# Placing ScalarE's one-hot quads and the order of a scan beat in a graph attention layer

## The edit

ScalarE's `hot` now makes one quad of one-hots at a call. Of the next group's four quads, the first is made between the third and fourth copy of transposed one-hots of this beat, the second and third at the old place, and the fourth in the next beat, behind the first two copies. In a scan beat TensorE sends the tips behind the first `total` instead of the second, the other totals move later, and VectorE's `sums` go with them: the second between the pass across the chunks and the scan back, the third behind the scan back, the fourth behind the scores. The edge data is turned through banks 0 and 1, those of the transposed one-hots, instead of 4 and 5, those of the totals; so its transposes wait for the one-hots' copies, and the next beat's first transposes wait until the edge data has been filled in.

```diff
--- before.py
+++ after.py
@@ -788,21 +788,30 @@
                     j = (b.j - 1) % DG
                     nc.scalar.copy(aT[:, P * j:P * (j + 1)], bank[3][:, 2 * P:3 * P]).then_inc(a_ready, 1)
 
-                def hot(g):
-
-                    if g == 0:
+                def hot(g, q):
+
+                    if not 0 <= g < ALLG:
+                        return
+                    if g == 0 and q == 0:
                         act.wait_ge(nrel_ready, 1)
-                    if g == GROUPS:
+                    if g == GROUPS and q == 0:
                         act.wait_ge(nrel_ready, 2)
-                    for q in range(QUADS):
-                        if g >= 2:
-                            act.wait_ge(agg_psum[QUAD - 1], QUADS * (g - 2) + q + 1)
-                        for s in range(QUAD * q, QUAD * (q + 1)):
-                            last = nc.scalar.activation(O[:, g % 2, s, :], iota, ACT.Abs, bias=nrel[:, G * g + s:G * g + s + 1])
-                        last.then_inc(abs_done, 1)
-                        act.wait_ge(abs_done, QUADS * g + q + 1)
-                        here = O[:, g % 2, QUAD * q:QUAD * (q + 1), :]
-                        nc.scalar.activation(here, here, ACT.Relu, bias=1.0, scale=-1.0).then_inc(O_ready, 1)
+                    if g >= 2:
+                        act.wait_ge(agg_psum[QUAD - 1], QUADS * (g - 2) + q + 1)
+                    for s in range(QUAD * q, QUAD * (q + 1)):
+                        last = nc.scalar.activation(O[:, g % 2, s, :], iota, ACT.Abs, bias=nrel[:, G * g + s:G * g + s + 1])
+                    last.then_inc(abs_done, 1)
+                    act.wait_ge(abs_done, QUADS * g + q + 1)
+                    here = O[:, g % 2, QUAD * q:QUAD * (q + 1), :]
+                    nc.scalar.activation(here, here, ACT.Relu, bias=1.0, scale=-1.0).then_inc(O_ready, 1)
+
+                def keep_turned(b, q):
+                    if not b.starts:
+                        return
+                    act.wait_ge(OT_psum, QUADS * b.a + q + 1)
+                    if b.a or q > 1:
+                        act.wait_ge(spread_done, QUADS * b.a + q - 1)
+                    nc.scalar.copy(OT[:, q % 2, :, :], bank[q % 2][:, :].rearrange("p (s e) -> p s e", s=QUAD)).then_inc(OT_ready, 1)
 
                 def beat(b):
                     if b.scores:
@@ -814,16 +823,16 @@
                         nc.scalar.copy(efT[:, :, :], bank[3][:, 0:2 * P].rearrange("p (a e) -> p a e", a=2)).then_inc(efT_ready, 1)
                     if b.scores and b.scans:
                         take_scores(b)
-                    if b.starts:
-                        for q in range(QUADS):
-                            act.wait_ge(OT_psum, QUADS * b.a + q + 1)
-                            if b.a or q > 1:
-                                act.wait_ge(spread_done, QUADS * b.a + q - 1)
-                            nc.scalar.copy(OT[:, q % 2, :, :], bank[q % 2][:, :].rearrange("p (s e) -> p s e", s=QUAD)).then_inc(OT_ready, 1)
+                    keep_turned(b, 0)
+                    keep_turned(b, 1)
+                    hot(b.a, 3)
+                    keep_turned(b, 2)
+                    hot(b.a + 1, 0)
+                    keep_turned(b, 3)
                     if b.scores and not b.scans:
                         take_scores(b)
-                    if 0 <= b.a + 1 < ALLG:
-                        hot(b.a + 1)
+                    hot(b.a + 1, 1)
+                    hot(b.a + 1, 2)
                     if b.starts:
                         if b.residual:
                             gathered(act, b.a)
@@ -1061,7 +1070,7 @@
                             for u in range(w):
                                 row = meta[:, 2 * t + u if d < DOMAINS else DG, :, :]
                                 last = v.tensor_copy(row.rearrange("p c (w h) -> p w c h", w=2),
-                                                     bank[4 + t % 2][:, u * 2 * P:(u + 1) * 2 * P].rearrange("p (w c h) -> p w c h", w=2, c=CHUNKS))
+                                                     bank[t % 2][:, u * 2 * P:(u + 1) * 2 * P].rearrange("p (w c h) -> p w c h", w=2, c=CHUNKS))
                             last.then_inc(filled, 1)
                     dve.wait_ge(filled, FILLED(b.n))
 
@@ -1125,15 +1134,15 @@
                         link = linked(s_chain, SCAN_LINKS * (b.n - 1))
                         scan_inside(b, link)
                         sums(b.before, 0)
+                        scan_across(b, link)
                         sums(b.before, 1)
-                        scan_across(b, link)
+                        scan_back(b, link)
                         sums(b.before, 2)
-                        sums(b.before, 3)
-                        scan_back(b, link)
                         if ranks:
                             rank_bucket(b.bucket)
                         fill_edge_data(b)
                         scores(b)
+                        sums(b.before, 3)
                         if b.border:
                             border(b)
                     else:
@@ -1165,6 +1174,8 @@
                     if not b.starts:
                         return
                     pe.wait_ge(O_ready, QUADS * b.a + q + 1)
+                    if q == 0 and Beat(b.x - 1).scans:
+                        pe.wait_ge(filled, FILLED(Beat(b.x - 1).n))
                     if b.a or q > 1:
                         pe.wait_ge(OT_ready, QUADS * b.a + q - 1)
                     for u in range(QUAD):
@@ -1241,9 +1252,10 @@
                     pe.wait_ge(scanned, b.n)
                     for t in range(META_PARTS):
                         if 2 * t * P < b.length:
+                            pe.wait_ge(OT_ready, QUADS * b.a + 3 + t)
                             for u in range(min(2, b.length // P - 2 * t)):
                                 for w, a in enumerate((aT, amax)):
-                                    last = nc.tensor.transpose(bank[4 + t % 2][:, (2 * u + w) * P:(2 * u + w + 1) * P], a[:, (2 * t + u) * P:(2 * t + u + 1) * P], ident)
+                                    last = nc.tensor.transpose(bank[t % 2][:, (2 * u + w) * P:(2 * u + w + 1) * P], a[:, (2 * t + u) * P:(2 * t + u + 1) * P], ident)
                             last.then_inc(turned, 1)
 
                 def beat(b):
@@ -1251,20 +1263,20 @@
                     if b.scans:
                         products(b)
                         total(b, 0)
-                        total(b, 1)
                         tips_across(b)
                         turn(b, 0)
                         turn(b, 1)
                         spread(b, 0)
-                        total(b, 2)
+                        total(b, 1)
                         turn(b, 2)
                         spread(b, 1)
-                        total(b, 3)
                         carries_back(b)
+                        total(b, 2)
                         turn(b, 3)
                         spread(b, 2)
                         spread(b, 3)
                         turn_edge_data(b)
+                        total(b, 3)
                     else:
                         turn(b, 0)
                         turn(b, 1)
```

## The program it belongs to

```python
h  = (x @ W_node.T).reshape(n, H, D)          # H = 8 heads, D = 16
ef = (edge_attr_16 @ W_edge.T).reshape(-1, H, D)
score = s_node_src[src] + s_node_dst[dst] + einsum('ehd,hd->eh', ef, a_edge)
score = leaky_relu(score)
seg_max = maximum(segment_max(score, dst), 0.0)
exp_s = exp(score - seg_max[dst])
w   = exp_s / (segment_sum(exp_s, dst)[dst] + 1e-09)
msg = h[src] * w[:, :, None]
x   = layernorm(x + elu(segment_sum(msg, dst)))
x   = layernorm(x + second_layer(x, edge_attr_128, src, dst))
```

## Baseline

| what | value |
|---|---|
| time, median of 3 (lowest to highest) | 3603.36 us (3598.51 to 3614.43) |
| profiled execution: its time, its span | 3607.91 us, 3606.0 us |
| PE busy, whole span | 1925.3 us (53%) |
| DVE busy, whole span | 1959.8 us (54%) |
| ACT busy, whole span | 1021.7 us (28%) |
| POOL busy, whole span | 2424.4 us (67%) |
| first layer's one-hot transposes (L1171), first to last start | 185.0 to 1315.4 us |
| first layer's gathers (L780) | 784, 759.0 us busy, mean 968 ns, 307.5 us idle before them, of that 231.8 "issue" |
| ACT copies of transposed one-hots (L822) | 208, 117.9 us busy, 549.6 us idle before them, of that 542.2 for PE |

### One profiled run, no edit

The page is one execution under the profiler, slowest core; times in us unless marked ns, Lnnn a source line. Parts: engine busy times, 40 slices in busy tenths (PEclk is TensorE's granted clock), DMA queues, the critical chain, the costliest instruction groups (busy, mean ns, idle before and its releaser), DMA issues. The chain is left out here.

```text
span 3606.0 us, 51751 instructions
## 1 busy us (share of the span) xinstructions
PE 1925.3 (53%) x9969; PEld 1767.9 (49%) x9970; DVE 1959.8 (54%) x4937; ACT 1021.7 (28%) x2896; POOL 2424.4 (67%) x2502
## 2 busy tenths in 40 slices
PE   4177777777777761433334333322555555565652
PEld 3176777677777651322323222222555545555552
DVE  3966676766666565222222222223666766666675
ACT  0144444444444442000000000001333333333341
POOL 0777776766666301777777777777777777777772
PEclk8567666766666665666655666665877777767776
DMA  3333333333333105666656566565666565665653
GB/s 91 70 70 71 69 66 64 68 66 64 66 65 61 40 23 144 176 168 154 168 155 163 162 156 169 159 126 147 161 166 161 155 172 151 169 159 151 175 135 86
DMA packets 693439, 436.55 MB, mean 121 GB/s; under 512 B 187156, under 2 KB 651310, under 8 KB 693166
## 3 DMA queue, kind: packets, MB, share of 16 engines
q1 hardware_dynamic: 610578, 258.30, 30.4%
q0 software_dynamic: 79872, 173.96, 17.9%
q10 hardware_dynamic: 2716, 1.37, 0.1%
HBM read 355.41 MB, written 77.99 MB: 120 GB/s over the span
## 5 line engine op out<-in xcount | busy, mean ns | idle before, releaser
L780 POOL DMA_INDIRECT ring<-h_rows,src_idx x784 | 759.0, 968 | 307.5 <-issue 231.8
L1583 POOL DMA_INDIRECT rows_by_src<-cross,idx_s x784 | 759.3, 968 | 266.1 <-issue 229.5
L1767 POOL DMA_INDIRECT got_rows<-x_rows,src_idx x784 | 765.6, 976 | 244.5 <-issue 235.9
L1682 PE MATMUL bank<-acc_odd,OT_s 128*128 x1664 | 373.2, 392 | 681.2 <-issue 611.2
L1682 PEld LDWEIGHTS bank<-acc_odd,OT_s 128*128 128x128 f32 x1664 | 321.6, 274 | 732.9 <-issue 726.4
L1860 PE MATMUL bank<-got_rows,O_c 128*128 128x128 f32 x1664 | 352.8, 379 | 491.2 <-DVE got_rows L1835 467.5
L1860 PEld LDWEIGHTS bank<-got_rows,O_c 128*128 128x128 f32 x1664 | 307.5, 277 | 532.1 <-DVE got_rows L1835 463.4
L1825 DVE TENSOR_TENSOR acc<-acc,bank 128x128 f32 x1664 | 463.6, 287 | 179.7 <-issue 118.4
L1659 DVE TENSOR_TENSOR cross<-ea_s,bank 128x512 f32<-128x512 f32 x208 | 143.0, 688 | 740.4 <-DMA rows_by_src<-cross,idx_s 696.7
L1779 ACT ACTIVATE OS_c<-const,nrel_c 128x128 f32<-128x128 f32 x832 | 263.3, 387 | 710.7 <-DVE nrel_c L1798 710.7
L1187 PEld LDWEIGHTS bank<-sdst,OT_b 128*128 128x128 f32 x1664 | 300.9, 267 | 187.7 <-issue 185.1
(11 more groups left out here) (278 smaller groups left out, 2250.3 us busy)
## 6 DMA issues: line engine op xcount, KB each, us to landing
srow<-rows_by_src SPq DMA_DIRECT2D x98, 576.0 KB
dstR<-in_dst SPq DMA_DIRECT2D x98, 512.0 KB, 8.4
ea_s<-in_ea SPq DMA_DIRECT2D x98, 512.0 KB, 11.8
ea_c<-in_ea SPq DMA_DIRECT2D x98, 512.0 KB
ring<-h_rows,src_idx POOLq DMA_INDIRECT x784
rows_by_src<-cross,idx_s POOLq DMA_INDIRECT x784, 2.3
got_rows<-x_rows,src_idx POOLq DMA_INDIRECT x784
ef<-in_ea SPq DMA_DIRECT2D x49, 128.0 KB, 3.2
```

Source lines behind the costliest of these rows:

```text
L780: nc.gpsimd.indirect_dma_start(ring[:, x % RING, s, :], None, m.H, bass.IndirectOffsetOnAxis(ap=at, axis=0)).then_inc(rows_in[x % RING], 16)
L1583: nc.gpsimd.indirect_dma_start(m.S, bass.IndirectOffsetOnAxis(ap=at, axis=0), cross[:, k, s, :], None).then_inc(put[k][q], 16)
L1682: last = nc.tensor.matmul(bank[q][:, u * P:(u + 1) * P], OT[:, k, QUAD * q + u, :], m.x1[:, bass.ds(blocks[u], 1), :].rearrange("p b f -> ...
L1767: nc.gpsimd.indirect_dma_start(got_rows[:, k, s, :], None, m.X1, bass.IndirectOffsetOnAxis(ap=at, axis=0)).then_inc(got[k][q], 16)
```

## Measured

Change in run time: -1.6%.

The change makes the kernel faster: 3540.42 us (3535.38 to 3547.14, four runs) against 3601.34 us before, a ratio of 0.9839 with a 95% interval of [0.9806, 0.9871]. By the ratio that is 58 us or 1.6%; the medians are 60.9 us apart. In the profiled executions the span falls from 3606.0 to 3541.1 us, and all of it lies in the first layer. ScalarE's exponential `ring<-gap_b`, one for each of the 52 groups, is a good marker of the beats.

A forecast was written before the change was run, and what follows sets the result against it. GpSimd's gathers were taken as the floor, with 88.5 us of their waiting nearly all the steady part could return. Twelve times four beats give 65 us, the last beats 10, about 70 off 3603: 3533 us, range 3490 to 3592.

The forecast's parts named there:

- The gathers' floor: First layer, GpSimd: 64 gathers take 80 us per four beats, about 88 now; the steady part can return at most 88.5 us.
- The exponential and copies 3.5 us earlier: Plain beats, ScalarE: two quads of 1.9 us each put into idle time bring exponential and copies some 3.5 us forward.
- A plain beat 1 to 1.5 us shorter: Plain beats: not all of the earlier exponential is won, as VectorE is close behind; 1 to 1.5 us less each.
- four short waits: Plain beat, VectorE: waits of about 0.91 us for block numbers, which with 12.15 us busy make 15.8 of 16.80.
- The scan beat 2 us shorter: Scan beat, 33.2 us: tips and carries some 4 us earlier, two moved sums behind the scan back; 2 us less.
- strongest counter-case: Scan beats lengthen 5 us or more by moved sums and edge-data wait, plain beats gain nothing: about 3660 us; slower 0.07.
- The last beats 10 us shorter: Last five or six beats of the first layer, without ranking and scans: 2 us less each, another 10 us.
- 65 us for twelve rounds: First layer's steady part: four beats give 5 to 6 us, taken 12 times, within the gathers' 88.

## Looking back

### Why the prediction was right, and where its terms were off

The forecast of 3533 us, 3490 to 3592, held: 3540 us. The main cause is the one it named: ScalarE, which works in program order, made four one-hot quads in one piece at a beat's end while an exponential that was ready, and the next group's copies, stood behind them. With the quads spread among the copies and nothing else changed, the kernel took 3553.08 us against 3597.06, ratio 0.9873 [0.9849, 0.9896]: 44 of some 58 us. On a chip where both were run, that alone gave 51 us and the whole change 57.

In what follows a round is four beats, a scan beat and three plain ones, a beat lasts from one exponential to the next, and "six rounds" are beats 20 to 44 in mid layer: 536.0 us before, 517.4 after.

- **The gathers' floor and what waits for it.** It was said that the steady part could give back at most the 88.5 us for which gathers waited. That held as a bound: the eleven rounds from beat 4 to 48 became 45.7 us shorter. In six rounds, where the work is the same, the gathers' wait fell from 52.3 to 34.6 us, about what the stretch lost. With VectorE's ranking taken out of the beats as well, six rounds took 485.8 us, the gathers waited 0.6 us, and the 387 of them in that stretch at 1.25 us make 484. The floor is real, and the change stops well short of it, at 517.4.
- **The exponential and copies 3.5 us earlier.** Right for the exponential: over the 18 plain beats of six rounds it started 0.77 us behind the start of its input on average instead of 4.04. TensorE's wait for the copies fell from 4.67 to 1.14 us in the beat ends read one by one, but over six rounds only by half, from 79.2 to 40.1 us.
- **A plain beat 1 to 1.5 us shorter.** This term was mis-sized: three plain beats of a round went from 57.8 to 56.6 us, 0.4 us each, and only the third won (19.13 to 17.10). VectorE was named as the next limit, but taken too lightly, as a sum of its busy time and four short waits. (The 16.80 us taken for a plain beat were a part of one: the whole is 18.93 us, with VectorE busy 13.77; by the same sum that leaves about 1.5 us, so the term hardly changes.) VectorE must add the last sums, prepare the next scan and weigh before TensorE can sum on, so TensorE's pause moved there: its wait for the weighing, 0.5 us in six rounds before, is 39.8 us after. That VectorE's load holds back the round is shown by ranking ahead of the beats: with it the change was worth 34.0 us in six rounds, with the ranking in place 18.6. That it holds the plain beats is not shown, for most of what the ranking gave back came out of the scan beat (29.67 to 25.69 us; three plain beats, 56.6 to 55.3), and the gathers' floor was reached there.
- **The scan beat 2 us shorter.** Right in size, 31.53 to 29.67, but not by the reason alone that was given. The new order by itself took the scan beat to 28.17 us and the next beat from 18.94 to 23.47; with it alone the kernel was slower, 3612.73 us against 3597.06, ratio 1.0041 [1.0022, 1.0060]. The forecast's strongest counter-case, that the moved sums and the next transposes' wait for the edge data cost 5 us or more a round, is this one, at 2.2 us a round (549.1 against 536.0 in six). It struck the plain beat behind the scan: the border's factor, which ScalarE must turn into an exponential before the next copies, now comes after the moved sums, and TensorE's new wait for the edge data is 19.5 us in six rounds. Beside the quads the order costs nothing: 3544.13 us with it and 3550.72 without on one chip, a difference that the intervals don't separate. Why the two together win more than the sum of each alone is only partly seen: with half the quads gone from the beat's end, the path from the factor to the next exponential is 16.1 us on average instead of 20.1.
- **The last beats 10 us shorter.** Too small: beats 48 to 55 went from 131.5 to 108.1 us, 5.1 of that in the beat with a short scan and 18.2 in the six behind it, 3 us each and not 2. The quads spread alone gave nearly all of it, 110.4 us. VectorE ranks nothing there; that this is why ScalarE's wait was worth more there is argued and not shown. TensorE's clock rose too, from 0.71 to 0.79.
- **TensorE's clock, not in the sum.** In six rounds the same 2,220 matmuls were busy 408.17 us before and 395.50 after, at granted clocks of 0.67 and 0.70, while TensorE's pauses only went from 127.8 to 121.9 us. So 12.7 of the 18.6 us saved there are shorter matmuls; how much of this made the gain and how much followed from it, no run separates.

The terms were 65 us for twelve rounds and 10 for the rest, which is 75, called about 70. Measured are 45.7 us in the eleven rounds from beat 4 to 48 and 23.4 behind them, and the first exponential came 3.8 us later. That the sum came out near is in part luck: one miss made up for the other.

For the order of work on ScalarE, the Trainium skill, "TensorE: Matmul & The Clock Gate", section "Architectural detail: the array is 16× 32×32, not 1× 128×128", says that ScalarE and VectorE take their queues strictly first in, first out; the trace agrees: an exponential whose input was ready at 753.81 us started at 757.68, behind the quads.

### What to carry to other kernels

On an engine that works in order, put the long work that nobody waits for into the gaps between the short work that somebody waits for; the busy share of a lightly used engine (ScalarE, 28%) says nothing of that, the start of a short instruction against the end of its input does. When such a wait is removed, size the gain by the next wait on the same loop, as a chain of instructions in order, not by the next engine's busy share. And moving work behind a result that one engine delivers early can put it ahead of another result that the next step needs: follow all that the next step waits for.

### What was not expected of the hardware

TensorE's clock took part in the result. The same 2,220 matmuls of six rounds in mid layer were 408.17 us busy before, 395.50 after the change and 363.60 with the ranking early as well, at granted clocks of 0.67, 0.70 and 0.76. The rest of the stretch, TensorE's pauses, came to 127.8, 121.9 and 122.2 us. So the 31.6 us that the early ranking took off the changed kernel are, for TensorE, all shorter matmuls. The sum of the pauses does not tell the clock: it was smallest, 118.7 us, with the ranking early and without the change, at 0.67. What raised the clock is not shown.

In single beats the clock can also fall. The first 10 us of TensorE's work behind the scan beat, before the change and with the scan order alone:

```profile
741.70:751.70 10.00, 9.96 (x67) 9.96 (x67) 7.01 (x15) 2.74 (x9) 4.70 (x5) 0.74 0.22 44
```

```profile
931.40:941.40 10.00, 10.00 (x46) 10.00 (x47) 6.52 (x14) 0.68 (x2) 7.54 (x8) 0.50 0.25 57
```

In the same time it did 67 matmuls at a clock of 0.74, about half of the time at 2.4 GHz, and 46 at 0.50, all of it at 1.2 GHz. Ahead of that, before the change, it had paused once, 4.96 us for ScalarE's copies; in the second kernel it had paused twice, 3.44 us ahead of the transposes that now wait for the edge data and 4.68 us for ScalarE. With the whole change that stretch is at 0.50 as well. Whether that is why the first plain beat behind the scan won nothing is not shown: from the spreading to the next exponential it took 14.6 us on average with the whole change and 14.8 with the quads alone. The Trainium skill, "TensorE: Matmul & The Clock Gate", section "What's actually happening", says that a gate sets the clock to one of these two levels by how busy the engine has been; the stretch at 0.50 agrees with the lower level, but over six rounds TensorE was busy 76, 76 and 75% of the time at 0.67, 0.70 and 0.76, so a share over so long a stretch does not show the clock.
